# Middle pass: mask rows and third image transposed by DMA, blur matrix applied with corner matmuls

## The chip, the core and the metric

The kernel runs on one core of one Trainium2 chip. The metric is device time in microseconds (us). TensorE (PE) does matmuls and transposes, VectorE (DVE), ScalarE (ACT) and GpSimd (POOL) work on rows of SBUF and PSUM, and SyncE (SP) issues the transfers of the 16 DMA engines. The kernel before takes 6415.52 us, the median of three runs (6413.06 to 6416.44).

## What is computed

The input is 8192 images of 8 channels x 16 x 16. Four layers each add to the image a function of the group-normalised image: a product with a tensor-train matrix, a 3 x 3 convolution with batch norm and relu, a mask, and a second convolution with batch norm and relu. The change lies in the third and fourth:

```python
def blur(m):                                  # 7x7 Gaussian, each channel by itself
    return jax.lax.conv_general_dilated(m, kern, window_strides=(1, 1), padding=[(PAD, PAD), (PAD, PAD)], ...)
mask = jnp.clip(x, 0.0, 1.0)
for _ in range(NUM_ITERS):                    # 2
    filtered = blur(mask)
    local_mean_sq = blur(mask * mask)
    local_var = jnp.maximum(local_mean_sq - filtered * filtered, 0.0)
    edge_weight = jnp.exp(-local_var * 10.0)
    mask = edge_weight * filtered + (1.0 - edge_weight) * mask
return (mask > THRESHOLD).astype(x.dtype)     # 0.5
...
x = x + _L2_conv_ref(_gn(x))
x = x + _L3_conv_ref(_gn(x), L3_conv_lin_w, L3_conv_lin_b, L3_conv_gamma, L3_conv_beta)
```

## The kernel before

Batch norm needs statistics of all images, so the kernel makes three passes over 64 tiles of 128 images. Pass 1 does the first two layers up to the convolution's raw result, pass 2 (`pass_2`, the only one that the change touches) the rest of the second layer, the mask and the last convolution's raw result, pass 3 the last batch norm. Images and raw results go through DRAM between passes, 1 MB for each tile and tensor.

A tile has its images on the 128 partitions ("rows"). For the blur it has to stand with pixels on partitions. `mask` holds it so: two halves of 128 pixels (upper and lower 8 image rows), 8 channels, 128 images. The channels are worked in two groups `cg` of four, each iteration `it` likewise, so one tile has eight units `u = 4*it + 2*cg + o`, where `o` is the output half. For each unit (`unit`, L888) TensorE computes `f` = blur of the mask and `q` = blur of its square, each as two f32 matmuls of 128 x 128 weights with 512 columns, one for each input half. Then ScalarE squares `f` (`fsquare`, L989); VectorE takes the difference of `f` and mask (L1108, L1111) and the variance `q - f*f` (L1114), both in `differences`; ScalarE the weight Exp (`weigh`, L996); VectorE their product (`weighted`, L1121). After iteration 0 GpSimd adds the product to the mask (L857), after iteration 1 VectorE compares (`threshold`, L1134) and writes `over`, 0 or 1 in f16. f and q have two PSUM banks each, one for each `o`.

`over` goes back to rows by 16 TensorE transposes (L939), VectorE adds it to the image (L1149, the third image x3), takes statistics, ScalarE normalises (L1011, `x3hat`). Sixteen f32 transposes (L975) turn x3hat into PSUM, ScalarE copies the f16 high part out (L1081), VectorE subtracts to get the low part (`x3_low`, L1125). The convolution (`conv`, L918) multiplies these by band matrices in f16, three products for each, in four groups of 512 columns; ScalarE copies each group to `y3` (L1022) and VectorE takes its statistics (L1176).

The order is written out by hand. Each engine has a function `slot(t)` which does one step of several tiles: the mask of tile t, the transposes into pixels of t+1, relu and additions of t+2 and t+3, the addition and normalisation of x3 of t-1, and the convolution and y3 of t-2. Every engine works through its list in order and waits on semaphores; slots 3 to 58 are a loop of four slots a turn. SyncE's list matters as well: a slot there waits for and issues one transfer after the other. In TensorE's slot the four pairs of units stand between two pairs of convolution groups, the mask transposes and the two sets of transposes above; four PSUM banks are shared by convolution and all transposes.

Below are the functions that the diff touches, as they were before.

Of the kernel before, what the change touches and what calls it, by code (L numbers as in the profile page):

```python
# [23 lines left out]
F16 = mybir.dt.float16  # L24
ALU = mybir.AluOpType
# [682 lines left out]
def pass_2(nc, tiles, x1_d, y1_d, factor, offset, b_hi, b_lo, c_hi, c_lo, ident, ident16, x3_d, y3_d, stats_d):  # L708
# [9 lines left out]
    with ExitStack() as ctx:  # L718
# [16 lines left out]
        x3hat = sb("p2_x3hat", [P, FEAT])  # L735
# [4 lines left out]
        weight = sb("p2_weight", [P, 4, UNIT])  # L740

        step = sb("p2_step", [P, 8, UNIT])
        over = sb("p2_over", [P, 2, C, P], F16)
        x3T_hi, x3T_lo = sb("p2_x3T_hi", [P, W, P], F16), sb("p2_x3T_lo", [P, W, P], F16)
# [18 lines left out]
        ps = ps[2:] + ps[:2]  # L763
        rows_ps = [bank[:].bitcast(F16) for bank in ps[2:]]
# [18 lines left out]
        tr_over = sem("p2_tr_over")  # L783
        x3_done = sem("p2_x3_done")
        x3hat_done = sem("p2_x3hat_done")
        tr_x3, x3_hi_done, x3_lo_done = sem("p2_tr_x3"), sem("p2_x3_hi"), sem("p2_x3_lo")
# [16 lines left out]

        @block.sync
        def _(sp):
# [3 lines left out]
            def slot(t):  # L809
# [75 lines left out]
        def _(pe):  # L885
            pe.wait_ge(blur_in, 16)

            def unit(t, it, cg, o):  # L888
                u = 4 * it + 2 * cg + o

                need(pe, fsq_done, t.times(8, u - 1))
                need(pe, diff_done, t.times(8, u - 1))
                pe.wait_ge(mask_done if it else mask_in, t.times(4, 2 * cg + 2))
                for h in range(2):
                    last = nc.tensor.matmul(f_ps[o][:], blur[:, h, P * o:P * o + P], flat(part(mask, t.place(2), cg, h)),  # L895
                                            start=(h == 0), stop=(h == 1))
                last.then_inc(f_done, 1)
                need(pe, var_done, t.times(8, u - 1))
                pe.wait_ge(sq_done[it], t.times(2, cg + 1))
                for h in range(2):  # L900
                    last = nc.tensor.matmul(q_ps[o][:], blur[:, h, P * o:P * o + P], flat(part(sq, it, cg, h)),  # L901
                                            start=(h == 0), stop=(h == 1))
                last.then_inc(q_done, 1)

            def conv(t, n):

                if n >= 2 and exists(t + 1, tiles):
                    pe.wait_ge(mask_in, t.times(4, n + 5))
# [448 lines left out]
```

## Time and profile before

| | |
|---|---|
| median of 3 runs | 6415.52 us |
| the profiled execution | 6415.08 us, span 6413.3 us |
| PE busy | 5739.4 us (89%) |
| DVE busy | 3475.8 us (54%) |
| ACT busy | 2651.7 us (41%) |
| POOL busy | 2027.6 us (32%) |
| DMA queue q1 | 813.78 MB, 40.6% of 16 engines |
| f matmuls of the blur (L895) | 966.6 us in 2048 records of 594 ns |
| q matmuls of the blur (L901) | 962.5 us in 2048 records of 592 ns |

Busy time is the union of an engine's instructions, so it can be shorter than their number times their mean: matmuls overlap at their ends. The page's count of instructions is by records; an f32 matmul of the code leaves two. The page cuts the span into 40 slices of 160 us. Slices 1 to 20 are pass 1, 21 to 37 pass 2, and the last three pass 3, in which DMA is the busy part and TensorE has nothing to do.

### The profile page before, as it was taken

To read this page: it belongs to the slowest core of one execution; us is meant where nothing else is said; L and a number is where in the kernel's file an instruction comes from. 1 tells how busy PE (TensorE), PEld (TensorE's weight loads), DVE (VectorE), ACT (ScalarE), POOL (GpSimd) and SP (SyncE) were. 2 spreads that over 40 slices of the span, in tenths; PEclk is the share of its full clock that TensorE was granted. 3 is DMA by queue.
4 is the path that set the end of the run, shared out by engine and by line. 5 is a ranking of instruction groups with operands and counts; after the bars stand their busy time and mean duration, and the time that the engine had idled before them with its cause. 6 is when DMAs were issued, how large, how long until landed. Compare 5 with 4: busy or idle time off the path is not lost. (4 is left out here: it accounts for less than half of the span.)

```text
span 6413.3 us, 85204 instructions
## 1 busy us (share of the span) xinstructions
PE 5739.4 (89%) x28328; PEld 3036.1 (47%) x28328; DVE 3475.8 (54%) x6477; ACT 2651.7 (41%) x4163; POOL 2027.6 (32%) x2127
## 2 busy tenths in 40 slices
PE   7999999999999999999949999999999999997000
PEld 4454445444544445444525555555555555554000
DVE  5333333333333333333338888888888888886333
ACT  3111111111111111111127777777777777763777
POOL 2333333333433333333313333333333333331000
PEclk9999999999999999999979999999999999998555
DMA  2444434443443344434432333223333333321999
GB/s 55 100 111 120 100 99 108 119 104 99 106 119 106 99 104 118 109 100 103 112 109 93 112 107 111 106 106 106 106 106 106 106 109 110 110 86 70 420 425 405
DMA packets 662433, 817.47 MB, mean 127 GB/s; under 512 B 575496, under 2 KB 579848, under 8 KB 580104
## 3 DMA queue, kind: packets, MB, share of 16 engines
q1 hardware_dynamic: 662160, 813.78, 40.6%
q8 instruction: 177, 2.90, 0.2%
q14 instruction: 96, 0.79, 0.0%
HBM read 340.74 MB, written 338.69 MB: 106 GB/s over the span
## 5 line engine op out<-in xcount | busy, mean ns | idle before, releaser
L566 PE MATMUL p_tt<-tt_hi,p_xT_hi 128*128 128x512 f16 x4096 | 1553.1, 379 | 24.4 <-DMA p_xT_lo<-p_x_lo 19.6
L566 PE MATMUL p_tt<-tt_lo,p_xT_hi 128*128 128x512 f16 x4096 | 1552.9, 379 | 0.0
L566 PE MATMUL p_tt<-tt_hi,p_xT_lo 128*128 128x512 f16 x4096 | 1552.9, 379 | 0.0
L655 DVE SCALAR_TENSOR_TENSOR p_x<-p_tt,p_x 128x512 f32<-128x512 f32 x256 | 177.0, 692 | 1520.7 <-PE p_tt L566 1520.7
L895 PE MATMUL p_f<-p_mask,p_blur 128*128 128x512 f32 x2048 | 966.6, 594 | 0.9 <-ACT p_fsq L989 0.9
L901 PE MATMUL p_q<-p_sq,p_blur 128*128 128x512 f32 x2048 | 962.5, 592 | 1.0 <-ACT p_sq L1005 1.0
L599 ACT ACTIVATE p_x_hi<-p_hat 128x512 f16<-128x512 f32 x256 | 161.1, 629 | 1938.2 <-DVE p_hat L673 1927.2
L857 POOL TENSOR_TENSOR p_mask<-p_mask,p_step 128x512 f32<-128x512 f32 x256 | 326.8, 1277 | 1352.0 <-DVE p_step L1121 1350.2
L566 PEld LDWEIGHTS p_tt<-tt_hi,p_xT_hi 128*128 128x128 f16 x4096 | 400.9, 98 | 506.8 <-DMA p_xT_lo<-p_x_lo 19.9
L566 PEld LDWEIGHTS p_tt<-tt_hi,p_xT_lo 128*128 128x128 f16 x4096 | 400.9, 98 | 483.7 <-issue 0.7
L566 PEld LDWEIGHTS p_tt<-tt_lo,p_xT_hi 128*128 128x128 f16 x4096 | 400.9, 98 | 475.0 <-issue 0.6
L901 PEld LDWEIGHTS p_q<-p_sq,p_blur 128*128 128x128 f32 x2048 | 389.0, 190 | 491.1 <-issue 472.6
L528 POOL TENSOR_TENSOR p_x_var<-p_x_mv,p_eps 128x1 f32<-128x1 f32 x256 | 106.0, 414 | 1529.2 <-DVE p_x_mv L662 1529.2
L895 PEld LDWEIGHTS p_f<-p_mask,p_blur 128*128 128x128 f32 x2048 | 374.7, 190 | 400.4 <-issue 398.6
L610 ACT ACTIVATE p_x_hi<-p_hat 128x512 f16<-128x512 f32 x256 | 147.1, 621 | 702.7 <-DVE p_hat L646 702.7
L1121 DVE SCALAR_TENSOR_TENSOR p_step<-p_weight,p_step 128x512 f32<-128x512 f32 x512 | 339.5, 683 | 179.9 <-ACT p_weight L996 179.3
L989 ACT ACTIVATE p_fsq<-p_f 128x512 f32<-128x512 f32 x512 | 304.0, 594 | 310.2 <-PE p_f L895 310.2
L1243 ACT ACTIVATE p_relu<-p_y,offset,factor 128x256 f32<-128x256 f32 x512 | 370.2, 806 | 143.7 <-DMA p_y<-y_rows 143.7
L1016 ACT ACTIVATE p_relu<-p_y,offset,factor 128x256 f32<-128x256 f32 x512 | 391.7, 828 | 60.3 <-DMA p_y<-y_rows 55.4
L585 PE MATMUL p_cv<-conv_hi,p_x1T_hi 128*128 128x256 f16 (+2 forms) x1408 | 376.0, 279 | 19.2 <-ACT p_y L619 12.3
L585 PE MATMUL p_cv<-conv_lo,p_x1T_hi 128*128 128x256 f16 (+2 forms) x1408 | 385.2, 278 | 0.0
L585 PE MATMUL p_cv<-conv_hi,p_x1T_lo 128*128 128x256 f16 (+2 forms) x1408 | 375.2, 278 | 0.0
(119 smaller groups left out, 8946.1 us busy)
## 6 DMA issues: line engine op xcount, KB each, us to landing
x_rows<-p_x SPq DMA_DIRECT2D x128, 1024.0 KB, 6.2
y_rows<-p_y SPq DMA_DIRECT2D x128, 1024.0 KB, 4.1
p_y<-y_rows SPq DMA_DIRECT2D x128, 1024.0 KB, 7.0
p_x<-x_rows SPq DMA_DIRECT2D x128, 1024.0 KB, 7.4
p_x<-in_x_dram SPq DMA_DIRECT2D x64, 1024.0 KB, 8.5
out_dram<-p_relu SPq DMA_DIRECT2D x64, 1024.0 KB, 9.1
p_xT_hi<-p_x_hi SPq DMA_TRANSPOSE x256, 2.4
p_xT_lo<-p_x_lo SPq DMA_TRANSPOSE x256, 2.5
```

Of the source, the lines that this page charges most:

```text
L566: last = nc.tensor.matmul(tt_ps[n % 2][:], a[:, k, :], group(b[:, k, :], n), start=(k == 0 and i == 0), stop=(k == BLOCKS - 1 and i == 2))
L585: last = nc.tensor.matmul(cv_ps[n % 2][:, o:o + P * (j1 - j0)], a[:, w_in, :], b[:, P * j0:P * j1], start=(i == 0 and v == 0), stop=(i == ...
L599: act.activation(part_of(x1_hi, g), hat[:, (g + 1) % 2, :].rearrange("p (w k) -> p w k", w=W), ACT.Copy).then_inc(x1_hi_done, 1)
L610: act.activation(group(x_hi, g), hat[:, g % 2, :], ACT.Copy).then_inc(x_hi_done, 1)
L655: dve.scalar_tensor_tensor(group(x1[:], g).rearrange("p (n k) -> p n k", k=W), tt_ps[g % 2][:].rearrange("p (k n) -> p n k", k=W), 1.0 / T ...
L857: pool.tensor_tensor(m, m, step[:, u, :], ALU.add).then_inc(mask_done, 1)
L895: last = nc.tensor.matmul(f_ps[o][:], blur[:, h, P * o:P * o + P], flat(part(mask, t.place(2), cg, h)), start=(h == 0), stop=(h == 1))
L901: last = nc.tensor.matmul(q_ps[o][:], blur[:, h, P * o:P * o + P], flat(part(sq, it, cg, h)), start=(h == 0), stop=(h == 1))
L989: act.activation(fsq[:, u % 4, :], f_ps[o][:], ACT.Square).then_inc(fsq_done, 1)
L1016: return act.activation(relu[:, HW * c:HW * c + HW].rearrange("b (h w) -> b h w", w=W), ys[:, t.place(2), :, H * c:H * c + H].rearrange("b ...
L1121: dve.scalar_tensor_tensor(step[:, u, :], weight[:, u % 4, :], 1.0, step[:, u, :], ALU.min, ALU.mult).then_inc(step_done, 1)
L1243: last = act.activation(relu[:, t.place(4), HW * c:HW * c + HW].rearrange("b (h w) -> b h w", w=W), ys[:, t.place(4), :, H * c:H * c + H]. ...
```

## The change

Four things change in `pass_2`.

Mask rows: SyncE transposes `over` by two DMA transposes (8 blocks of 128 x 128 f16 each) into a new SBUF buffer `over_rows`; VectorE's addition reads that instead of PSUM.

Third image: ScalarE writes `x3hat` in the order pixel column, channel, row, reading x3 with a stride; ScalarE's high part and VectorE's low part are now taken in rows, and SyncE transposes both by one DMA transpose each (16 blocks). The convolution waits for both to land, once, ahead of its first group.

Blur: since a 7 x 7 blur reaches only three image rows into the other half, only a 64 x 64 corner of each cross matrix is not zero. The matmuls of a pair of units are now eight: f for both halves with the full matrix, then their two corners; then the same for q. The corners use different rows and columns of the array (`tile_position`).

Buffers: the weight's buffer goes, Exp writes over `var`. The convolution and the mask transposes use the four shared banks in another order, with their waits changed to match.

```diff
@@ sync
                 if exists(t - 1, tiles):
+                    sp.wait_ge(over_done, t.times(2))
+                    sp.sem_inc(turn_clear, 1)
+                    need(sp, x3_done, t.times(2, -2))
+                    sp.sem_inc(turn_clear, 1)
+                    for o in range(2):
+                        sp.dma_start_transpose(out=over_rows[:, :, o, :], in_=flat(over[:, o])).then_inc(over_in, 16)
                     sp.wait_ge(x3_done, t.times(2))
...
                     sp.dma_start(x3_d[t.times(1, -1)], x3[:]).then_inc(x3_stored, 16)
+                    sp.wait_ge(x3_lo_done, t.times(4))
+                    sp.sem_inc(turn_clear, 1)
+                    need(sp, conv_done, t.times(4, -4))
+                    sp.sem_inc(turn_clear, 1)
+                    for out, rows in ((x3T_hi, x3_hi), (x3T_lo, x3_lo)):
+                        sp.dma_start_transpose(out=out[:], in_=rows[:].rearrange("p w k -> p (w k)")).then_inc(x3T_in, 16)
                 if exists(t - 2, tiles):
                     sp.wait_ge(y3_done, t.times(4, -4))
@@ tensor
-            def unit(t, it, cg, o):
...
+            def blur_pair(t, it, cg):
+
+                u = 4 * it + 2 * cg
+                top, low = slice(0, P // 2), slice(P // 2, P)
+                m = [flat(part(mask, t.place(2), cg, h)) for h in range(2)]
+                s = [flat(part(sq, it, cg, h)) for h in range(2)]
                 pe.wait_ge(mask_done if it else mask_in, t.times(4, 2 * cg + 2))
...
+                for o in range(2):
+                    need(pe, fsq_done, t.times(8, u + o - 1))
+                    need(pe, diff_done, t.times(8, u + o - 1))
+                    nc.tensor.matmul(f_ps[o][:], blur[:, o, P * o:P * o + P], m[o], start=True, stop=False, skip_group_check=True)
+                nc.tensor.matmul(f_ps[0][low], blur[top, 1, P // 2:P], m[1][top], start=False, stop=True,
+                                 tile_position=(0, P // 2), skip_group_check=True).then_inc(f_done, 1)
+                nc.tensor.matmul(f_ps[1][top], blur[low, 0, P:P + P // 2], m[0][low], start=False, stop=True,
+                                 tile_position=(P // 2, 0), skip_group_check=True).then_inc(f_done, 1)
                 pe.wait_ge(sq_done[it], t.times(2, cg + 1))
...
+                for o in range(2):
+                    need(pe, var_done, t.times(8, u + o - 1))
+                    nc.tensor.matmul(q_ps[o][:], blur[:, o, P * o:P * o + P], s[o], start=True, stop=False, skip_group_check=True)
...
             def conv(t, n):
...
+                if n == 0:
+                    pe.wait_ge(x3T_in, t.times(32, 32))
                 steps = list(conv_steps(n))
                 for i, (w_in, j0, j1) in enumerate(steps):
-                    if w_in % 4 == 0 or i == 0:
-                        pe.wait_ge(x3_lo_done, t.times(4, max(n, w_in // 4) - 7))
@@ scalar
-                act.activation(weight[:, u % 4, :], var[:, u % 4, :], ACT.Exp, scale=-10.0).then_inc(weight_done, 1)
+                act.activation(var[:, u % 4, :], var[:, u % 4, :], ACT.Exp, scale=-10.0).then_inc(weight_done, 1)
...
+            def normalise_x3(t):
+                need(act, x3_lo_done, t.times(4))
+                act.wait_ge(rooted[1], t.times(1, 1))
+                for g in range(GROUPS):
+                    act.activation(part_of(x3hat, g), group(x3[:], g).rearrange("p (k w) -> p w k", w=W), ACT.Identity,
+                                   bias=shift[1][:, g:g + 1], scale=rstd[1][:, g:g + 1]).then_inc(x3hat_done, 1)
+
+            def high_x3(t):
+                need(act, x3T_in, t.times(32))
+                need(act, x3_lo_done, t.times(4))
+                for g in range(GROUPS):
+                    act.wait_ge(x3hat_done, t.times(4, g + 1))
+                    act.activation(part_of(x3_hi, g), part_of(x3hat, g), ACT.Copy).then_inc(x3_hi_done, 1)
@@ vector
+            def x3_low(t, g):
+                dve.wait_ge(x3_hi_done, t.times(4, g + 1))
+                need(dve, x3T_in, t.times(32))
+                dve.tensor_tensor(part_of(x3_lo, g), part_of(x3hat, g), part_of(x3_hi, g), ALU.subtract).then_inc(x3_lo_done, 1)
...
+                    dve.wait_ge(over_in, t.times(32))
                     for j in range(2):
-                        dve.wait_ge(tr_over, t.times(2, j - 1))
-                        dve.tensor_tensor(x3[:, 1024 * j:1024 * j + 1024], rows_ps[j],
-                                          xs[:, (t - 1).place(4), 1024 * j:1024 * j + 1024], ALU.add).then_inc(x3_done, 1)
+                        at = slice(FEAT // 2 * j, FEAT // 2 * j + FEAT // 2)
+                        dve.tensor_tensor(x3[:, at], over_rows[:].rearrange("p c o b -> p (c o b)")[:, at],
+                                          xs[:, (t - 1).place(4), at], ALU.add).then_inc(x3_done, 1)
```

TensorE, the last pair of units of a slot (iteration 1, group 1), before. `p_f` and `p_q` are the PSUM banks of f and q, `p_blur` the blur matrix:

```order
L975 MATMUL p_a<-ident,p_x3hat 128x128 x8
L73 REGISTER_ALU
L895 MATMUL p_f<-p_mask,p_blur 128x512 x2
L901 MATMUL p_q<-p_sq,p_blur 128x512 x2
L73 REGISTER_ALU
L895 MATMUL p_f<-p_mask,p_blur 128x512 x2
L901 MATMUL p_q<-p_sq,p_blur 128x512 x2
```

and in the changed kernel, where the last matmul of the convolution stands ahead of it:

```order
L942 MATMUL p_b<-conv_hi,p_x3T_lo 128x256
L73 REGISTER_ALU
L914 MATMUL p_f<-p_mask,p_blur 128x512
L73 REGISTER_ALU
L914 MATMUL p_f<-p_mask,p_blur 128x512
L915 MATMUL p_f<-p_mask,p_blur 64x512
L917 MATMUL p_f<-p_mask,p_blur 64x512
L922 MATMUL p_q<-p_sq,p_blur 128x512 x2
L923 MATMUL p_q<-p_sq,p_blur 64x512
L925 MATMUL p_q<-p_sq,p_blur 64x512
```

The unit with o = 0 had its f and its q before any matmul of the unit with o = 1. Now the first f bank is complete with L915, behind the full matmul of the second unit, and no q matmul stands before the last f matmul.

SyncE, from the y3 store of one slot to the x3 store of the next, before:

```order
L823 DMA y_rows<-p_y 128x2048 [waits p2_y3_done]
L825 ISA [waits p2_y3_stats]
L825 DMA y_stats<-p_y_st 128x48
L814 ISA [waits p2_relu_done]
L814 DMA p_y<-y_rows 128x2048
L816 REGISTER_ALU
L818 DMA p_x<-x_rows 128x2048 [waits p2_x3_done]
L820 ISA
L820 DMA x_rows<-p_x 128x2048
```

and in the changed kernel, where the two transposes of the third image stand ahead of the y3 store:

```order
L836 DMA_TRANSPOSE p_x3T_hi<-p_x_hi 128x16x128 [waits p2_x3_lo,p2_conv]
L836 DMA_TRANSPOSE p_x3T_lo<-p_x_lo 128x16x128
L839 DMA y_rows<-p_y 128x2048 [waits p2_y3_done]
L841 ISA [waits p2_y3_stats]
L841 DMA y_stats<-p_y_st 128x48
L818 ISA [waits p2_relu_done]
L818 DMA p_y<-y_rows 128x2048
L820 REGISTER_ALU
L825 DMA_TRANSPOSE p_over_rows<-p_over 128x8x128 [waits p2_over,p2_x3_done]
L825 DMA_TRANSPOSE p_over_rows<-p_over 128x8x128
L828 DMA p_x<-x_rows 128x2048 [waits p2_x3_done]
```

The mask rows' transposes stand behind the y3 store and the next load of y, and all three stand behind the third image's transposes.

## Rows read from the trace of the kernel before

**Rows 1.** Busy time in 4000:4400: us, PE, PEld, DVE, ACT, POOL (xinstructions), PEclk, DMA, GB/s.
```profile
4000.00:4400.00 400.00, 400.00 (x1804) 224.57 (x1803) 327.50 (x631) 285.58 (x448) 128.16 (x141) 1.00 0.31 108
```

**Rows 2.** TensorE in time order: start us, us, engine, line, out<-in, xcount.
```profile
4502.45 1.88 PE L895 MATMUL p_f<-p_mask,p_blur 128*128 128x512 f32 x4
...
4504.17 1.88 PE L901 MATMUL p_q<-p_sq,p_blur 128*128 128x512 f32 x4
...
4509.32 0.22 PE L918 MATMUL p_a<-conv_hi,p_x3T_hi 128*128 128x128 f16 x1
...
4513.08 1.06 PE L975 MATMUL p_b<-ident,p_x3hat 128*128 128x128 f32 x8
...
4514.89 1.88 PE L895 MATMUL p_f<-p_mask,p_blur 128*128 128x512 f32 x4
```

**Rows 3.** VectorE in time order, in square brackets the idle time before.
```profile
4494.85 2.35 DVE L1149 TENSOR_TENSOR p_x<-p_a,p_x 128x1024 f32<-128x1024 f16 x2
...
4501.14 0.66 DVE L1111 SCALAR_TENSOR_TENSOR p_step<-p_f,p_mask 128x512 f32<-128x512 f32 x1
...
4513.92 2.71 DVE L1176 BATCH_NORM_STATS2 p_y_st<-p_y 128x6 f32<-128x256 f32 x8 [3.93 <-ACT p_y L1022]
...
4516.54 0.68 DVE L1108 SCALAR_TENSOR_TENSOR p_step<-p_f,p_mask 128x512 f32<-128x512 f32 x1
...
4518.52 0.69 DVE L1114 SCALAR_TENSOR_TENSOR p_var<-p_q,p_fsq 128x512 f32<-128x512 f32 x1
...
4523.93 1.27 DVE L1125 TENSOR_TENSOR p_x3T_lo<-p_a,p_x3T_hi 128x512 f16<-128x512 f32 x2
...
4534.34 2.35 DVE L1149 TENSOR_TENSOR p_x<-p_a,p_x 128x1024 f32<-128x1024 f16 x2
```

**Rows 4.** ScalarE in time order, in the same slot.
```profile
4493.58 0.62 ACT L996 ACTIVATE p_weight<-p_var 128x512 f32<-128x512 f32 x1
...
4500.20 3.76 ACT L1016 ACTIVATE p_relu<-p_y,offset,factor 128x256 f32<-128x256 f32 x5
...
4505.11 2.92 ACT L1011 ACTIVATE p_x3hat<-p_x,p_shift,p_rstd 128x512 f32<-128x512 f32 x4
```

**Rows 5.** SyncE's queue at the end of the first pass.
```profile
3251.75 1.89 SPq L478 DMA_TRANSPOSE p_x1T_hi<-p_x_hi  x1
...
3253.68 2.57 SPq L478 DMA_TRANSPOSE p_x1T_lo<-p_x_lo  x1
...
3256.30 0.87 SPq L492 DMA_DIRECT2D y_rows<-p_y  x1
```

**Rows 6.** DMA issues of 3250:3275: xcount, KB, us to landing.
```profile
y_rows<-p_y SPq DMA_DIRECT2D x2, 1024.0 KB, 4.2
...
p_x1T_hi<-p_x_hi SPq DMA_TRANSPOSE x1, 4.5
...
p_x1T_lo<-p_x_lo SPq DMA_TRANSPOSE x1, 4.8
```

**Rows 7.** SyncE's queue in the middle pass.
```profile
4536.72 0.35 SPq L818 DMA_DIRECT2D p_x<-x_rows  x1
...
4537.27 0.35 SPq L820 DMA_DIRECT2D x_rows<-p_x  x1
```

**Rows 8.** DMA issues of 4000:4400, as in rows 6.
```profile
p_x<-x_rows SPq DMA_DIRECT2D x10, 1024.0 KB, 6.5
...
x_rows<-p_x SPq DMA_DIRECT2D x10, 1024.0 KB, 8.6
```

**Rows 9.** Busy time in three stretches of 1 us, columns as in rows 1.
```profile
3252.00:3253.00 1.00, 0.00 (x0) 0.00 (x0) 0.68 (x3) 0.29 (x1) 0.00 (x0) 1.00 0.04 7
...
3257.00:3258.00 1.00, 0.00 (x0) 0.00 (x0) 0.00 (x0) 0.00 (x0) 0.00 (x0) 0.50 1.36 319
...
3264.00:3265.00 1.00, 1.00 (x13) 0.81 (x11) 0.00 (x0) 0.00 (x0) 0.00 (x0) 1.00 0.00 0
```

**Rows 10.** The thresholds' tile: duration ns min/median/max, first and last start us, forms.
```profile
L1134 DVE SCALAR_TENSOR_TENSOR p_over<-p_mask,p_step x256: 675/681/686, 3382.4 to 5868.0; 128x512 f16<-128x512 f32 x128
```

More of the change, by code:

```diff
@@ L734, in pass_2 @@
         x3 = sb("p2_x3", [P, FEAT])
-        x3hat = sb("p2_x3hat", [P, FEAT])
+        x3hat = sb("p2_x3hat", [P, W, CH])
         mask = sb("p2_mask", [P, 2, 2, C, P])
@@ L802, in flat, with part_of @@
             return ap.rearrange("p c b -> p (c b)")
+        def part_of(rows, g):
+            return rows[:, :, CH // GROUPS * g:CH // GROUPS * g + CH // GROUPS]
         @block.sync
@@ L923, in slot @@
             def slot(t):
-                cur, nxt, prv, old = (exists(t + k, tiles) for k in (0, 1, -1, -2))
+                cur, nxt, old = (exists(t + k, tiles) for k in (0, 1, -2))
                 if cur:
-                    unit(t, 0, 0, 0)
-                    unit(t, 0, 0, 1)
+                    blur_pair(t, 0, 0)
                 if old:
-                    conv(t, 0)
-                    conv(t, 1)
-                if prv:
-                    for j in range(2):
-                        if old:
-                            pe.wait_ge(x3_lo_done, t.times(4, j - 5))
-                        pe.wait_ge(over_done, t.times(2, j - 1))
-                        for k in range(8):
-                            last = nc.tensor.transpose(rows_ps[j][:, P * k:P * k + P], over[:, k % 2, CG * j + k // 2, :], ident16)
-                        last.then_inc(tr_over, 1)
+                    conv(t - 2, 0)
+                    conv(t - 2, 1)
                 if cur:
-                    unit(t, 0, 1, 0)
-                    unit(t, 0, 1, 1)
+                    blur_pair(t, 0, 1)
                 if nxt:
@@ L959, in slot @@
                 if cur:
[L960 to L961 removed]
+                    blur_pair(t, 1, 0)
                 if old:
[L963 to L976 removed]
+                    conv(t - 2, 2)
+                    conv(t - 2, 3)
                 if cur:
[L978 to L979 removed]
+                    blur_pair(t, 1, 1)
             slots(pe, slot, -3, 3, tiles - 5, tiles + 1)
@@ L1005, in square, with normalise @@
                 act.activation(part(sq, it, cg), part(mask, t.place(2), cg), ACT.Square).then_inc(sq_done[it], 1)
-            def normalise(t, i, out, source, done):
-                act.wait_ge(rooted[i], t.times(1, 1))
+            def normalise(t):
+                need(act, tr_mask, t.times(4))
+                act.wait_ge(rooted[0], t.times(1, 1))
                 for g in range(GROUPS):
-                    last = act.activation(group(out, g), group(source, g), ACT.Identity, bias=shift[i][:, g:g + 1],
-                                          scale=rstd[i][:, g:g + 1])
-                last.then_inc(done, 1)
+                    last = act.activation(group(xhat[:], g), group(xs[:, t.place(4)], g), ACT.Identity, bias=shift[0][:, g:g + 1],
+                                          scale=rstd[0][:, g:g + 1])
+                last.then_inc(xhat_done, 1)
+            def normalise_x3(t):
[10 more added lines that the diff above has]
+                    act.activation(part_of(x3_hi, g), part_of(x3hat, g), ACT.Copy).then_inc(x3_hi_done, 1)
             def relu_y1(t, c):
```

81 lines of the change are left out of this document (25 added, 56 removed).

## The prediction

> **What bounds the kernel now.** I read the page's overview first: TensorE 89% busy, and the pass in the middle (slices 21 to 37 of 40) the only part that the change touches. Then one stretch of that pass by busy time: in 400 us TensorE is busy for 400.00, VectorE for 327.5, ScalarE for 285.6 [rows 1]. So the pass runs at TensorE's pace, and VectorE is the next limit. Then the pass in order of time. One slot (the loop's step for one tile) is 39.49 us, from one first addition of the third image to the next (4494.85 and 4534.34, [rows 3]). The first and last threshold give the same over the pass: 3382.4 to 5868.0 is 63 slots of 39.45 [rows 10].
>
> TensorE's row of four blur matmuls takes 1.72 from start to start (4502.45, 4504.17), and its last one ends 0.16 after the next has begun (1.88) [rows 2]. The profile splits each f32 matmul of the code into two records, so one matmul of the code is 0.86. Two convolution groups take 4513.08 - 4509.32 = 3.76, and the sixteen transposes of the third image 1.81 (to 4514.89) [rows 2].
>
> VectorE works strictly in program order, and two of its points close a ring through every slot. A is the start of the addition that takes the transposed mask rows. L is the end of the last low-part subtraction of the third image (4523.93 + 1.27 = 4525.20). Before: A to L 30.35, of which 3.93 is the wait for the fourth y3 copy; L to the next A 9.14 [rows 3].
>
> **The change part by part.** *What TensorE loses.* The transposes of mask rows and third image go (1.81 for the second alone). Of 32 blur matmuls a slot, 16 become corner matmuls of 64 x 64 weights with the same 512 columns. No row shows a matmul on part of the array. Price from both sides: as long as any other, 0.86, one behind the other; or the two corners of a pair wholly side by side. I take the middle: an f32 matmul passes twice (two records of 0.43), the instructions issue in order, so the second corner's first pass can lie beside the first corner's second pass, and a pair of corners costs 3 x 0.43 = 1.29. A slot is then 8 x (1.72 + 1.29) + 7.52 + some 1.8 for the mask transposes = 33.4 on TensorE. That alone would take 6 us off; but then TensorE is no longer what sets the slot, and the ring through A and L does.
>
> *L to A, by the queue.* SyncE's list now has, in order: the two x3T transposes (after L), the y3 store, the statistics, the next y load, and only then the two transposes of the mask rows. The nearest case is the last tile of the first pass, where the same two 16-block transposes start with idle DMAs: the first is issued at 3251.75, the second at 3253.68 and lands 4.8 later (3258.48), the 1 MB store issued at 3256.30 lands 4.2 later (3260.50) [rows 5, 6]. From the first issue that is 6.7 for x3T and 8.75 for the store. The next 1 MB lands 2.7 later: of two issued at 4536.72 and 4537.27 one takes 6.5 and the other 8.6 [rows 7, 8]. The mask rows are 16 blocks, half of x3T; the second 16 blocks of [rows 5, 6] land 3258.48 - 3256.25 = 2.2 behind the first. Sum: 0.1 + 8.75 + 2.7 + 2.2 = **13.8**, where 9.14 was. The second threshold, for which SyncE waits, is six instructions behind L, two in 1.27 [rows 3], so done at L + 3.8; the y load is issued at about L + 6, and the threshold hides.
>
> *L to A, by the convolution.* The weight Exp of the second unit stands on ScalarE behind both y3 copies, and VectorE's use of it stands ahead of A. x3T landed 6.8, convolution 3.76 + 0.16, the copy as long as the Exp, 0.6, Exp 0.62, product 0.69 [rows 4] = 12.6. So even where the mask rows come early, L to A is 12.6. I take 13.8.
>
> *A to L.* VectorE's work is 30.35 - 3.93 = 26.4; the additions and subtractions keep their sizes, and the mere move of their operands from PSUM to SBUF I price at zero (an end of -0.1 each would be 0.5 a slot). Two waits come in. (a) The f matmuls of a pair now stand together: the second may only start once VectorE has read the bank of the previous pair's second unit. In the pair of iteration 1, group 0, that is the difference at 4501.14, so at A + 6.95 [rows 3]. Then 0.86 + 1.29 (f) + 3.01 (q) + 3.76 (convolution) + 0.76 (drain and copy) gives the y3 copy at A + 16.6, where VectorE, freed of the wait, would be at 4509.99, A + 15.1. Part of this 1.5 is ScalarE: x3hat now reads with a stride of 16. relu reads strided, 256 columns in 3.76 / 5 = 0.75, and x3hat 512 unstrided in 2.92 / 4 = 0.73 [rows 4], so I allow up to 1.2 for each of four. (b) The last pair of the slot. Before, unit 6 had its own f and q matmuls long done: from the difference of unit 5 to the variance of unit 6 it is 4518.52 - 4516.54 = 1.98 [rows 3]. Now unit 6 is complete only after f of unit 7, which waits for that same difference, and its q stands behind all four f: 0.68 + 0.05 + 0.86 + 1.29 + 3 x 0.86 + 0.16 = 5.6. That adds 3.65. A to L = 26.4 + 1.5 + 3.65 = **31.55**.
>
> *Sum.* 31.55 + 13.8 = 45.35, against 39.45.
>
> *The clock.* TensorE has finished its last pair about 2.2 after L (its f waits for the last difference, a variance and four subtractions before L, so L - 3.0; then 5.2) and stands until x3T lands at L + 6.9: 4.7 us idle in each slot, where it had none. In the same wait for two transposes at the end of the first pass TensorE is idle at 3252 with the granted clock still 1.00, and idle at 3257 with 0.50 (1.2 GHz); it can work again from 3258.5 (landed), and at 3264 the clock is back at 1.00 (2.4 GHz) [rows 6, 9]. A fall costs about 5.5 x 0.5 = 2.75 of matmul time; 1.55 of it shows in L to A (12.6 + 2.75 = 15.35 for 13.8), and about 1.0 in A to L, 2.5 in all. I take it in one slot of three, 0.8.
>
> 46.2 - 39.45 = 6.7; 62 slots run in full overlap, 415 us; the tail has the DMA path in place of TensorE transposes, some 10 more. The profiled execution itself took 6415.1 (span 6413.3, 1.8 around it); 6415.1 + 425 = **6840**, and the median of the runs, 6415.5, stands the same.
>
> The Trainium skill bears on the corners. TensorEngine Tiling (Array Packing), Key Properties, says that different tiles execute weight loads and matmuls in parallel; by that the corners of a pair would be wholly hidden in each other, 3 x 0.43 less on the ring and about 6760. The same list says that changing the tiling mode drains TensorE, which speaks against this change: every blur group changes it twice. If a drain is the 0.16 that a matmul row shows beyond the next start, an estimate is some 0.8 a slot, 50 us. No row of this case shows either.
>
> **The rivals.** *1, the corners run one after the other:* for it, no two matmuls of the full array overlap by more than the 0.16; 1.3 more on the ring (46.65) but a shorter idle stretch, so no fall of the clock: 7.2 x 62 + 10, 6870. *2, the clock falls in each slot:* for it, the idle stretch is as long as those that end in 0.50; against it, they are few. 47.85, so 6946. *3, corners side by side and mask rows early:* the 16 DMA engines are at 0.31 [rows 1] and may take the small packets first; the convolution path of 12.6 is left, 42.85, so 6636. *4, faster:* everything new is hidden. Mechanism: x3T and mask rows land before VectorE asks, at L + 9.14, and f and q of unit 6 are ready; then VectorE's 26.4 + 9.14 = 35.6 sets the slot, 3.9 less, 6173. It decides at the ring: faster needs the two waits (a, b) plus the extra of L to A to stay under 3.93. Against it: the convolution path alone takes 3.5 of them.
>
> **How the numbers follow.** Forecast 0.40, rival 1 0.20, rival 2 0.17, rival 3 0.15, rival 4 0.05, and 0.03 that the pieces balance out. A difference of 0.2%, 13 us, is what can be told from none. Faster 0.05, same 0.03, slower 0.92. Ends: below, rival 3 with a little of (b) back, 6665; above, serial corners with the clock falling in most slots (46.65 + 1.6), 6985.
>
> **What would show it.** Right: a slot of 45 to 47; in the waits VectorE idle for some 4.5 before the addition of mask rows, released by the DMA of the mask rows; a new wait of 3 to 4 between unit 5's difference and unit 6's variance, for TensorE; TensorE idle for x3T; mask rows landing over 6 us after their issue. The starts of the two corner matmuls tell 0 from 0.43 and 0.86 apart. Wrong: mask rows landed before L + 9, or a slot under 39.5.

## The result, and the profile after

The kernel after takes 7118.08 us (median of four runs, 7112.48 to 7131.41), the kernel before 6415.98 on the same chip (four runs, 6413.06 to 6418.51). The ratio is 1.1097, with a 95% interval of 1.1078 to 1.1117: 702 us slower, where 425 was forecast. The sign was right, the size was not, and the time lies 133 us above the range. Below, a time with a range in brackets is the median of four runs; every other time of an experiment is a single run.

First the busy times of one stretch of the middle pass. Columns: the stretch (from:to) and its length, then the busy time of PE, PEld, DVE, ACT and POOL (with instructions), the granted TensorE clock, the DMA share, GB/s.

```profile
4000.00:4400.00 400.00, 308.42 (x1153) 124.27 (x1152) 264.75 (x495) 239.86 (x350) 103.51 (x112) 0.87 0.42 115
```

TensorE is busy for 308 of 400 us, where it was for 400.00 [rows 1]; VectorE for 265 instead of 327.5. Nothing is full any more, and the granted clock is 0.87. The thresholds say what a slot costs over the whole pass. Columns: durations, then first and last start.

```profile
L1140 DVE SCALAR_TENSOR_TENSOR p_over<-p_mask,p_step x256: 681/684/686, 3384.2 to 6547.4; 128x512 f16<-128x512 f32 x128
```

6547.4 - 3384.2 = 3163.2 is 63 slots of 50.2, where [rows 10] gave 39.45. The 10.76 more for each of 63 slots are 678 of the 702 us; the rest is nearly all behind the last threshold.

One slot on VectorE in order of time. Columns: start, duration, engine, line, operation, count, and in brackets the idle time before it and what ended it.

```profile
4802.37 2.78 DVE L1157 TENSOR_TENSOR p_x<-p_over_rows,p_x 128x1024 f32<-128x1024 f16 x2 [0.78 <-DMA p_over_rows<-p_over]
...
4819.46 2.71 DVE L1184 BATCH_NORM_STATS2 p_y_st<-p_y 128x6 f32<-128x256 f32 x8 [1.15 <-ACT p_y L1033]
4822.08 0.68 DVE L1114 SCALAR_TENSOR_TENSOR p_step<-p_f,p_mask 128x512 f32<-128x512 f32 x1
4822.67 0.68 DVE L1120 SCALAR_TENSOR_TENSOR p_var<-p_q,p_fsq 128x512 f32<-128x512 f32 x1
4827.20 0.69 DVE L1114 SCALAR_TENSOR_TENSOR p_step<-p_f,p_mask 128x512 f32<-128x512 f32 x1 [3.85 <-ACT p_fsq L987]
4829.49 0.69 DVE L1120 SCALAR_TENSOR_TENSOR p_var<-p_q,p_fsq 128x512 f32<-128x512 f32 x1 [1.59 <-PE p_q L925]
...
4833.70 2.49 DVE L1132 TENSOR_TENSOR p_x_lo<-p_x3hat,p_x_hi 128x512 f16<-128x512 f32 x4
...
4849.92 0.69 DVE L1127 SCALAR_TENSOR_TENSOR p_step<-p_var,p_step 128x512 f32<-128x512 f32 x1 [6.41 <-ACT p_var L993]
4851.45 2.72 DVE L1157 TENSOR_TENSOR p_x<-p_over_rows,p_x 128x1024 f32<-128x1024 f16 x2 [0.84 <-DMA p_over_rows<-p_over]
```

This is the ring of the prediction. A is 4802.37, L is 4833.70 + 2.49 = 4836.19, the next A is 4851.45. Two of the waits that were forecast stand in it: 3.85 and 1.59 between the difference of unit 5 (4822.08) and the variance of unit 6 (4829.49), and ahead of A 6.41 for the Exp behind the convolution, then 0.84 for the mask rows. [rows 3] has the same points in a slot of 39.49.

The same slot on TensorE: f and q matmuls of the slot's last pair (iteration 1, group 1), from 4829.39 on the f matmuls of the next tile's first pair (iteration 0, group 0), then the first matmul of the convolution. An f32 matmul of the code leaves two records.

```profile
4818.62 1.02 PE L914 MATMUL p_f<-p_mask,p_blur 128*128 128x512 f32 x2
4822.90 2.05 PE L914 MATMUL p_f<-p_mask,p_blur 128*128 128x512 f32 x2 [3.25 <-DVE p_step L1114]
...
4826.47 1.98 PE L922 MATMUL p_q<-p_sq,p_blur 128*128 128x512 f32 x4
4828.38 0.64 PE L923 MATMUL p_q<-p_sq,p_blur 64*64 64x512 f32 x1
4828.39 0.64 PE L925 MATMUL p_q<-p_sq,p_blur 64*64 64x512 f32 x1
4828.86 0.59 PE L923 MATMUL p_q<-p_sq,p_blur 64*64 64x512 f32 x1
4828.87 0.59 PE L925 MATMUL p_q<-p_sq,p_blur 64*64 64x512 f32 x1
4829.39 1.13 PE L914 MATMUL p_f<-p_mask,p_blur 128*128 128x512 f32 x2
4833.33 2.04 PE L914 MATMUL p_f<-p_mask,p_blur 128*128 128x512 f32 x2 [2.82 <-DVE p_step L1114]
...
4843.14 0.39 PE L942 MATMUL p_a<-conv_hi,p_x3T_hi 128*128 128x256 f16 x1 [3.34 <-DMA p_x3T_lo<-p_x_lo]
```

The two corners of a pair start 0.01 apart (4828.38 and 4828.39, then 4828.86 and 4828.87): they run wholly side by side. Look at the two rows `x2` with 2.05 and 2.04: the same two records took 1.02 at 4818.62. Each stands behind a wait for VectorE, of 3.25 and 2.82. The granted clock of single microseconds there (columns as in the first view):

```profile
4822.00:4823.00 1.00, 0.10 (x1) 0.13 (x1) 1.00 (x3) 0.00 (x0) 0.00 (x0) 0.84 0.03 8
4823.00:4824.00 1.00, 1.00 (x2) 0.37 (x2) 0.35 (x1) 0.00 (x0) 0.00 (x0) 0.50 0.00 0
4833.00:4834.00 1.00, 0.67 (x1) 0.50 (x2) 1.00 (x3) 0.18 (x1) 0.00 (x0) 0.50 0.00 0
4834.00:4835.00 1.00, 1.00 (x2) 0.00 (x0) 1.00 (x3) 1.00 (x2) 0.00 (x0) 0.50 0.00 0
4843.00:4844.00 1.00, 0.86 (x4) 0.57 (x5) 0.51 (x1) 0.00 (x0) 0.41 (x1) 0.58 0.94 393
```

0.50 is TensorE's lower level, 1.2 GHz. It falls in both waits, and once more at the end of the wait of 3.34 for the third image (0.58 at 4843). From 4838.25 on SyncE issues these (queue rows; start, time to issue):

```profile
4838.25 2.54 SPq L836 DMA_TRANSPOSE p_x3T_lo<-p_x_lo  x1
4840.89 0.88 SPq L839 DMA_DIRECT2D y_rows<-p_y  x1
...
4842.49 1.00 SPq L818 DMA_DIRECT2D p_y<-y_rows  x1
4843.75 5.61 SPq L825 DMA_TRANSPOSE p_over_rows<-p_over  x2
```

And over 4000 to 4400 the transfers land this long after their issue (columns: engine, operation, count, KB each, median us):

```profile
y_rows<-p_y SPq DMA_DIRECT2D x8, 1024.0 KB, 4.9
p_y<-y_rows SPq DMA_DIRECT2D x8, 1024.0 KB, 7.1
p_over_rows<-p_over SPq DMA_TRANSPOSE x16, 6.5
...
p_x3T_lo<-p_x_lo SPq DMA_TRANSPOSE x8, 5.0
```

The y load lands at 4842.49 + 7.1 = 4849.6, that is L + 13.4, and the mask rows just ahead of A, L + 15.2.

I cut the slot at the prediction's points, as the mean of the slots between 4000 and 4830 us (16 in the kernel after), for each kernel from its VectorE rows. "Difference 5" is the start of the difference of unit 5, "variance 6" that of the variance of unit 6:

| us a slot | A to y3 statistics | to difference 5 | to variance 6 | to L | L to A | slot | time |
|---|---|---|---|---|---|---|---|
| before | 19.09 | 2.63 | 1.96 | 6.68 | 9.14 | 39.5 | 6416 |
| forecast | 16.6 | 2.63 | 5.6 | 6.7 | 13.8 | 45.35 (+0.8) | 6840 |
| after | 17.45 | 2.63 | 7.65 | 6.70 | 15.57 | 50.0 | 7118 |

### The profile page after: what moved, and what is told of

The parts are those of the page before. It is cut to its first block and busy times, and to the rows that moved or that the text cites. A ratio compares the mean times of both kernels' runs of the same rounds, so it can differ in the third digit from the quotient of the medians.

```text
span 7115.2 us, 81158 instructions
## 1 busy us (share of the span) xinstructions
PE 5690.6 (80%) x26280; PEld 2616.2 (37%) x26280; DVE 3522.3 (50%) x6477; ACT 2783.8 (39%) x4163; POOL 2039.5 (29%) x2127
## 5 line engine op out<-in xcount | busy, mean ns | idle before, releaser
L914 PE MATMUL p_f<-p_mask,p_blur 128*128 128x512 f32 x1024 | 632.1, 713 | 517.8 <-DVE p_step L1114 385.2
L922 PE MATMUL p_q<-p_sq,p_blur 128*128 128x512 f32 x1024 | 572.7, 686 | 0.0
L1127 DVE SCALAR_TENSOR_TENSOR p_step<-p_var,p_step 128x512 f32<-128x512 f32 x512 | 339.7, 684 | 345.7 <-ACT p_var L993 345.4
L1120 DVE SCALAR_TENSOR_TENSOR p_var<-p_q,p_fsq 128x512 f32<-128x512 f32 x512 | 349.9, 683 | 253.0 <-PE p_q L925 253.0
L914 PEld LDWEIGHTS p_f<-p_mask,p_blur 128*128 128x128 f32 x1024 | 176.7, 211 | 760.6 <-issue 756.9
L942 PE MATMUL p_a<-conv_hi,p_x3T_hi 128*128 128x256 f16 (+2 forms) x704 | 236.6, 340 | 243.4 <-DMA p_x3T_lo<-p_x_lo 243.4
L993 ACT ACTIVATE p_var<-p_var 128x512 f32<-128x512 f32 x512 | 312.9, 624 | 269.1 <-DVE p_var L1120 269.1
```

Source lines behind the costliest of these rows:

```text
L914: nc.tensor.matmul(f_ps[o][:], blur[:, o, P * o:P * o + P], m[o], start=True, stop=False, skip_group_check=True)
L922: nc.tensor.matmul(q_ps[o][:], blur[:, o, P * o:P * o + P], s[o], start=True, stop=False, skip_group_check=True)
L942: last = nc.tensor.matmul(ps[n][:, at:at + P * (j1 - j0)], a[:, w_in, :], b[:, P * j0:P * j1], start=(i == 0 and v == 0), stop=(i == len(s ...
L993: act.activation(var[:, u % 4, :], var[:, u % 4, :], ACT.Exp, scale=-10.0).then_inc(weight_done, 1)
L1120: dve.scalar_tensor_tensor(var[:, u % 4, :], q_ps[o][:], 1.0, fsq[:, u % 4, :], ALU.mult, ALU.subtract).then_inc(var_done, 1)
L1127: dve.scalar_tensor_tensor(step[:, u, :], var[:, u % 4, :], 1.0, step[:, u, :], ALU.min, ALU.mult).then_inc(step_done, 1)
```

## The experiments

All ran beside the kernel before, whose median lay between 6415.6 and 6417.5 each time.

### Each half alone

The first keeps both DMA paths and takes the blur back to full matrices, unit by unit:

```diff
-            def blur_pair(t, it, cg):
+            def unit(t, it, cg, o):
...
+                for h in range(2):
+                    last = nc.tensor.matmul(f_ps[o][:], blur[:, h, P * o:P * o + P], flat(part(mask, t.place(2), cg, h)),
+                                            start=(h == 0), stop=(h == 1))
...
+            def blur_pair(t, it, cg):
+                unit(t, it, cg, 0)
+                unit(t, it, cg, 1)
```

> The changed kernel with the blur as it was before: f and q of one unit, then of the next, full 128 x 128 matmuls (32 a slot); the DMA transposes stay. Theory A (three separate causes: the f-first pairing, the queue, the clock falling in TensorE's waits): the wait of unit 6 for unit 5's difference goes, A to L falls from 34.6 to about 28, L to A stays near 15.3 (queue), so a slot of 43.3 and some 6655 us; the granted clock falls once a slot, in the wait for x3T, not three times. Theory B (the DMA transposes are all of it): 7100 as the changed kernel. Theory C (they are harmless, the blur pairing is all of it): 6415.

It took 6746.61, 331 slower than before. A slot is 44.4: difference 5 to variance 6 is back at 1.79, L to A stays at 15.36. So the whole of the DMA part is in L to A, 6.2 a slot, less 1.2 that A to the y3 statistics gets back. (The two additions take 3.3 there for 2.35, so without that it would get back more.) That this is the work of the transposes that TensorE no longer has is likely and not shown.

The second is the kernel before with the blur of after:

```diff
-                    unit(t, 0, 1, 0)
-                    unit(t, 0, 1, 1)
+                    blur_pair(t, 0, 1)
...
```

> The kernel before with only the blur changed to pairs with f first and corner matmuls; TensorE transposes as before. Theory A: A to L grows by the wait between unit 5's difference and unit 6's variance (7.4 where 2.0 was, with the clock fallen; 5.0 without), L to A stays near 9.5: slot 41 to 42.5, 6510 to 6600 us. Theory B: TensorE has less work, so VectorE's list of 35.6 sets the slot, faster than before, about 6200. Theory C: 7000 or more.

It took 6628.23, 213 slower, and beyond the upper end of what I expected. L to A is 8.88, difference 5 to variance 6 is 5.87, so wait (b) exists without any DMA in play. The two halves add up to 544, and together they cost 702. Most of what is beyond the sum, some 2.5 a slot, stands between difference 5 and variance 6: 7.65 with both parts, where the blur alone had 5.87. The granted clock is lower with both as well: 0.93 in the first experiment, 0.97 in the second, 0.88 in the kernel after (3500 to 5500 us).

### The clock

The kernel after with more f32 matmuls for TensorE in its three waits (they write banks whose contents are overwritten afterwards):

```diff
+            def keep_busy(bank, count):
+                for _ in range(count):
+                    nc.tensor.matmul(bank[:], blur[:, 0, 0:P], blur[:].rearrange("p h n -> p (h n)"),
+                                     start=True, stop=True, skip_group_check=True)
...
+                    if o == 0 and it == cg:
+                        keep_busy(f_ps[0], 3 if it else 3)
...
+                    keep_busy(ps[0], 4)
```

> The changed kernel with filler matmuls (f32, the blur matrix on itself, 0.86 us each, into a bank that is free and overwritten next) where TensorE stands: three ahead of f of pair (1,1), three ahead of f of pair (0,0), four ahead of the convolution's wait for x3T. The results are unchanged. Clock theory: granted clock back to 1.00 over the slot, unit 5's difference to unit 6's variance from 7.4 to about 5, A to L down by some 2.3, L to A unchanged since the mask rows' landing ends it: slot 47.9, about 6975 us. Rival (the clock falls are off the path): 7118 or, if a filler is late, more.

7039.02, 79 faster than after. Its row of the stretch 3500 to 5500:

```profile
3500.00:5500.00 2000.00, 1784.56 (x6781) 739.43 (x6780) 1337.04 (x2540) 1225.83 (x1797) 523.10 (x573) 0.96 0.44 118
```

Clock 0.96, and difference 5 to variance 6 is 5.87, exactly that of the second experiment. So of the 7.65, 1.78 is the slow clock. The gain is smaller than 1.78 x 63 = 112, since A to the y3 statistics grew by 0.8. The clock is behind that too. Now it falls in a pair that has no fillers ahead of it (iteration 1, group 0), in 11 of 16 slots. One of them, from the second f of that pair to the y3 statistics, behind a wait of 2.82 for VectorE:

```profile
4044.97:4057.60 12.63, 12.63 (x49) 5.39 (x50) 8.19 (x18) 8.28 (x11) 9.60 (x10) 0.75 0.24 96
```

In the slots without the fall the same stretch takes 9.56. L to A did not move, 15.6: it ends with the mask rows, for which VectorE waits 2.6 in each slot, and there the clock does not decide.

### SyncE's order

The kernel after with the y3 store ahead of the wait for the low part, and the mask transposes ahead of the y load:

```diff
-                if exists(g, tiles):
-                    need(sp, relu_done, t.times(1, 3))
-                    sp.dma_start(ys[:, g.place(2)].rearrange("p w k -> p (w k)"), y1_d[g.times(1)]).then_inc(y_in[g.place(2)], 16)
                 if exists(t - 1, tiles):
...
+                if exists(g, tiles):
+                    need(sp, relu_done, t.times(1, 3))
+                    sp.dma_start(ys[:, g.place(2)].rearrange("p w k -> p (w k)"), y1_d[g.times(1)]).then_inc(y_in[g.place(2)], 16)
...
+                if exists(t - 2, tiles):
+                    sp.wait_ge(y3_done, t.times(4, -4))
+                    sp.dma_start(y3_d[t.times(1, -2)], y3[:].rearrange("p w k -> p (w k)")).then_inc(y3_stored, 16)
...
```

> The changed kernel with SyncE's list in another order: y3 store and statistics ahead of the wait for x3's low part, mask rows' transposes ahead of the next y load. Queue theory: the mask rows land some 5 us earlier (L + 10), and L to A falls only to the convolution path (x3T landed 7.1, convolution at fallen clock 5.3, copy, Exp, product: 14.4), from 15.6: slot 1.1 shorter, about 7050 us. Also the y3 copies no longer wait for the previous y3 store, which takes 4 us from single slots. Rival (the queue is not what holds the mask rows): unchanged, 7118.

6979.25, 139 faster than after; L to A fell from 15.57 to 13.84, now set by the convolution: VectorE never waits for the mask rows. In 7 of 16 slots, in which the granted clock is 1.00 in the convolution, it is 12.7; in the others, at 0.55 to 0.64, it is 14.3 to 15.0. But a new cost came up in the addition itself. VectorE's rows of it, and GpSimd's of the same moment, both from the order of time:

```profile
4502.15 1.27 POOL L875 TENSOR_TENSOR p_mask<-p_mask,p_step 128x512 f32<-128x512 f32 x1 [22.23 <-DVE p_step L1129]
...
4505.78 3.43 DVE L1159 TENSOR_TENSOR p_x<-p_over_rows,p_x 128x1024 f32<-128x1024 f16 x2
4505.94 2.19 POOL L875 TENSOR_TENSOR p_mask<-p_mask,p_step 128x512 f32<-128x512 f32 x1 [2.52 <-DVE p_step L1129]
```

Two additions take 3.43 in every slot, in after 2.36 to 3.43 and 2.68 in the mean, and in before 2.35 [rows 3]; GpSimd's mask update takes 2.19 beside them and 1.27 alone. GpSimd has all its operands in SBUF in this kernel. In before the addition, one of whose operands was in PSUM, took the same everywhere, though GpSimd's update ran beside the first of the two in each slot (durations in ns: least, median, greatest):

```profile
L1149 DVE TENSOR_TENSOR p_x<-p_a,p_x x102: 1212/1215/1218, 3507.5 to 5483.3; 128x1024 f32<-128x1024 f16 x102
```

Now both operands are in SBUF, and the same row reads 1217/1756/2299 in this experiment. The Trainium skill (SBUF — State Buffer, "SBUF: two separate sides") says that VectorE with two SBUF inputs and a GpSimd instruction that reads SBUF exclude each other for a whole instruction. The trace agrees in the main: one after the other the three would take 2.43 + 1.27 = 3.70, and they took 3.43; GpSimd's update ends at 4508.13, and the second addition 1.08 behind it, nearly the whole of the 1.21 that it takes alone.

The same with four fillers ahead of the convolution:

```diff
+                    keep_busy(ps[0], 4)
```

> The run with SyncE's other order, and four filler matmuls of 0.86 us ahead of the convolution's wait for x3T, so that the convolution runs at the full clock. If the convolution path ends L to A there: L to A from 13.84 to some 12.7, slot 46.7, about 6910 us. If it is still a transfer: unchanged, 6979.

6959.83, 20 less than the fourth; between two single runs that is little (four runs of the kernel after lie 19 apart), and the slot's parts say more: L to A is 13.2 in the mean and 12.9 to 13.0 in most slots, with the clock at 1.00 in the convolution of each, against the 12.6 that the prediction worked out for the convolution path. A to L did not get shorter, as it would have if the clock ahead of the convolution mattered there.

### The order of the differences

Wait (b), and the waits of TensorE for VectorE, exist since the second f of a pair waits for a difference that VectorE does after a variance. Here both differences of a pair, and both squares of ScalarE, come ahead of the variances:

```diff
-                    differences(t, 1, 1, 0)
+                    difference(t, 1, 1, 0)
+                    difference(t, 1, 1, 1)
+                    variance(t, 1, 1, 0)
...
-                    differences(t, 1, 1, 1)
+                    variance(t, 1, 1, 1)
```

> The changed kernel with only the order of VectorE and ScalarE altered: the differences of both units of a pair (which free both f banks) stand together ahead of their variances, and the squares of both units likewise; in the last pair unit 5's difference stands ahead of the y3 statistics. Pairing theory (f of the second unit waits for a late difference): the wait between difference and variance of 7.65 goes, A to L from 34.5 to some 29, L to A stays 15.6 as the queue sets it: slot 44.6, about 6780 us; granted clock falls once a slot. Rival (the queue and the clock set the slot whatever the order): above 7000.

6750.51, 368 faster than after, and within 4 of the first experiment, which has no pairs at all. So with this order the pairs cost nothing, and as long as the DMA paths set the slot they give nothing either. A to L is 28.8. What is left is in the waits (columns: who waited for whom, us in total, times, longest), stretch 3500 to 5500:

```profile
ACT p_y L1033 <- PE p_a L942: 396.3, 90, 7.5
DVE p_step L1130 <- ACT p_var L993: 375.1, 45, 8.8
...
PE p_a L942 <- DMA p_x3T_lo<-p_x_lo: 327.8, 45, 7.7
```

TensorE waits 7.3 for x3T in each of 45 slots. The blur finishes early, and the DMA path has nothing left to hide behind.

### Both kinds of fix, and none of the DMA

The first of these puts the early differences and SyncE's order together, moves convolution groups 0 and 1 behind the second blur pair (so that TensorE has work while x3T is on its way), the y3 copies with them, and two Exps ahead:

```diff
+                    blur_pair(t, 0, 1)
...
-                if cur:
-                    blur_pair(t, 0, 1)
```

> All repairs on the changed kernel: early differences, SyncE's other order (y3 store early, mask rows ahead of the y load), the first two convolution groups behind the blur pair (0,1), their y3 copies behind the weight Exps on ScalarE, and Exps of units 4 and 5 ahead of the squares of 6 and 7. L to A is then the mask rows' own transfer behind x3T: 4 to wait for the threshold, landed at about L + 9 to 10; A to L 26.5 to 28. Slot 36 to 38, 6240 to 6330 us. If the transfers hold L to A at 13 or more, 40 to 41 and 6450 to 6500.

6249.52 (6247.75 to 6251.9, ratio 0.974, 0.9724 to 0.9756). A slot is 36.3, and VectorE is the fullest engine now:

```profile
3500.00:5500.00 2000.00, 1820.72 (x8033) 781.97 (x8034) 1837.26 (x3416) 1648.58 (x2425) 698.34 (x770) 1.00 0.57 160
```

So the change of this case is worth 2.6% once the orders of four engines are adapted to it. What each of these orders gives was not measured one by one.

The other is the kernel before, with the corner matmuls and the early differences, and all transposes still on TensorE:

```diff
-                    unit(t, 0, 1, 0)
-                    unit(t, 0, 1, 1)
+                    blur_pair(t, 0, 1)
...
-                    differences(t, 0, 1, 0)
+                    difference(t, 0, 1, 0)
+                    difference(t, 0, 1, 1)
+                    variance(t, 0, 1, 0)
```

> The kernel before (TensorE transposes) with corner pairs and with the differences and squares of a pair standing together. Pairing theory: TensorE has 33 to 36 us of work in a slot, VectorE's list of some 35.6 with its Exp waits sets it; A to L 27 to 28.5, L to A 8.9: slot 36.5 to 37.5, about 6260 us, faster than the kernel before. Rival (a pair costs more than the early difference gives back): 6500 or more.

**6181.19** (6179.28 to 6181.88), ratio 0.9632 (0.9616 to 0.9648): the fastest of all. Its row for 3500 to 5500:

```profile
3500.00:5500.00 2000.00, 1987.87 (x9996) 947.92 (x9992) 1870.75 (x3480) 1566.63 (x2471) 714.08 (x786) 1.00 0.34 118
```

TensorE is nearly full again and at 1.00, with slots of 35.6. Against the second experiment (6628.23) only the order of VectorE's and ScalarE's instructions differs, and that is 447 us.

To see whether the gain is the corners' or the order's, the same kernel with full cross matrices:

```diff
-                nc.tensor.matmul(f_ps[0][low], blur[top, 1, P // 2:P], m[1][top], start=False, stop=True,
-                                 tile_position=(0, P // 2), skip_group_check=True).then_inc(f_done, 1)
+                nc.tensor.matmul(f_ps[0][:], blur[:, 1, 0:P], m[1], start=False, stop=True, skip_group_check=True).then_inc(f_done, 1)
...
```

> The kernel before with the differences standing together and the blur in pairs, but the cross parts as full 128 x 128 matmuls (32 full ones a slot) instead of corners. If the corners are what frees TensorE (a pair of corners 1.0, a pair of full ones 1.72): 39.5 of work in a slot again, TensorE sets it, 6415 to 6450 us. If the order alone gave the gain: 6181 as with corners.

6419.64: no gain, so pairs and order without the corners give nothing. The 238 us between the two are the corners', 3.8 a slot. Whether the DMA transposes would pay beside the orders of this kernel was not tried: the kernel of 6249.52 differs from it in the convolution's place too.

Last, the adapted kernel with DMA for the third image alone; the mask rows go back to TensorE:

```diff
-                    for o in range(2):
-                        sp.dma_start_transpose(out=over_rows[:, :, o, :], in_=flat(over[:, o])).then_inc(over_in, 16)
...
+                        pe.wait_ge(over_done, t.times(2, j - 1))
+                        for k in range(8):
+                            last = nc.tensor.transpose(rows_ps[j][:, P * k:P * k + P], over[:, k % 2, CG * j + k // 2, :], ident16)
```

> The run with all repairs, but with the mask rows transposed by TensorE (0.9 us a slot) as in the kernel before, while the third image stays with the DMA. The addition then waits for no transfer: L to A from 9.89 to about 7.2 (as with TensorE transposes), A to L stays 26.4: slot 33.7, about 6080 us. Rival: the x3T transfer is still on the path through the convolution, slot 36 and 6250 us as before; or the second bank pair shared again by mask rows and mask transposes adds a wait, 35 to 36.

A miss: 6369.52 (6367.99 to 6369.86, ratio 0.9926, 0.991 to 0.9943), 120 us slower than with both DMA paths, where I expected 170 faster. TensorE around the mask transposes:

```profile
4500.54 0.62 PE L956 MATMUL p_b<-ident,p_over 128*128 128x128 f16 x8
4504.85 1.01 PE L956 MATMUL p_b<-ident,p_over 128*128 128x128 f16 x8 [3.69 <-DVE p_over L1155]
4505.65 3.07 PE L909 MATMUL p_f<-p_mask,p_blur 128*128 128x512 f32 x4
4508.66 0.64 PE L910 MATMUL p_f<-p_mask,p_blur 64*64 64x512 f32 x1
4508.66 0.64 PE L912 MATMUL p_f<-p_mask,p_blur 64*64 64x512 f32 x1
...
4509.66 1.98 PE L917 MATMUL p_q<-p_sq,p_blur 128*128 128x512 f32 x4
```

L to A did fall, from 9.88 to 7.75, as expected. But the transposes stand in TensorE's list ahead of a blur pair and wait 3.69 for the threshold; the pair behind them starts late and, with the granted clock at 0.50 for most of it, takes 3.07 for four records instead of 1.88. The wait stands in each of the 52 slots of 3500 to 5500, 190.7 us in all. A to the y3 statistics is 20.5 instead of 16.55. I had asked what VectorE waits for and not what stands behind the waiting transposes.

## Why the prediction was right or wrong

*What bounds it.* Right: the ring through A and L set the slot, not TensorE's amount of work. The terms without a new wait came out as forecast (2.63 and 6.70).

*Wait (b), difference 5 to variance 6.* The mechanism was right: with the clock up it is 5.87 (second and third experiment), forecast 5.6. That it came so near has some luck in it: the corners in it are shorter than forecast (1.01 for 1.29) and the full matmuls beside them longer (1.91 for 1.72). With the clock down it is 7.65.

*The clock.* This is the step that failed in its mechanism. The prediction looked for idle time only between L and the landing of x3T, and took one fall in three slots, 0.8. In the slot shown the clock falls three times, and two of these falls lie in TensorE's waits for VectorE's differences, one in wait (b) and one in the first pair of the next tile. The prediction had both as the times at which the f matmuls start (its L - 3.0 is the second; it came at L - 2.86); it did not ask how long TensorE stands there (3.25 and 2.82). Between difference 5 and variance 6 the clock costs 1.78 a slot, and in A to the y3 statistics another 0.4 (below), 2.2 for the 0.8. Rival 2, a fall in each slot at 6946, was nearer than the forecast. The case at the end of the first pass [rows 6, 9] had shown a fall in an idle stretch of over 4; no row that the prediction rests on showed that one of about 3 does as well.

*L to A.* The other step that failed, by its size: forecast 13.8, measured 15.57. The queue was right in kind: in 14 of the 16 slots VectorE waits for the mask rows last. But the wait of some 4.5 for them that the prediction named as its sign is 0.84 in the slot shown, since the Exp behind the convolution, at the slow clock, comes at L + 13.7 and holds VectorE for 6.41 before. The third image landed as forecast (the convolution starts at 4843.14, L + 6.95, for 6.9). The y3 store landed at L + 9.6 for a forecast 8.85, the y load 3.8 behind it for 2.7, the mask rows 1.8 behind that for 2.2. The prices came from idle or other queues [rows 5 to 8]; why they are longer here no run shows. Taking the queue's part away left 13.84 (fourth experiment), keeping TensorE busy too about 13.0, so the convolution's path of 12.6 was the close second that the prediction named.

*The operands' move from PSUM to SBUF*, priced at zero: wrong. The two additions take 2.68 in the mean instead of 2.35, and up to 3.43 where GpSimd's update falls on them. The strided x3hat took 4.76 for four, 1.19 each, and the 1.2 allowed for it held.

*A to the y3 statistics.* 0.85 more than forecast. The additions are 0.33 of it, since they put off the difference for which the second f of iteration 1's first pair waits. The clock is 0.4. From that f to the y3 statistics the prediction added up 9.68; in 12 of the 16 slots it is 9.56 to 9.65, and in the other four 11.0 to 11.2. One of each kind (columns as in the first view; 0.85 and 1.00 are the granted clock):

```profile
4159.25:4170.46 11.21, 11.21 (x49) 4.78 (x49) 8.12 (x18) 8.27 (x11) 9.18 (x10) 0.85 0.28 107
4411.38:4420.94 9.56, 9.56 (x49) 4.41 (x49) 8.09 (x17) 8.31 (x11) 7.54 (x10) 1.00 0.35 132
```

TensorE is busy throughout in both, with the same records, and only the clock differs.

*The corners.* The forecast of 1.29 for two lay between "one behind the other" and "side by side". They are side by side: 4828.38 to the next f at 4829.39 is 1.01. Parallel execution, as the Trainium skill has it (TensorEngine Tiling (Array Packing), Key Properties), is thus what the trace shows. The same list's drain at a change of mode fits it too, though no run separates it: 1.01 instead of 0.86, and four full records take 1.91 from start to start (4826.47 to 4828.38) instead of 1.72, so 0.34 for each group, some 2.7 a slot. The prediction's estimate of 0.8 a slot was a slip: two changes in each of eight groups at its 0.16 are 2.6. The group as a whole was 2.92 for a forecast 3.01.

*The sum.* 0.85 + 2.05 + 1.77 = 4.7 a slot beyond the 45.35, of which the 0.8 for the clock had covered a part. Over the pass 678 for 415, and 24 outside it for 10: that is the 277 between forecast and result. Neither failed step alone takes the time out of the range: by the prediction's 62 slots the clock's 2.2 in place of 0.8 makes some 6925, and L to A at 15.57 some 6950; both make some 7035. (The range's upper end, 48.25 a slot, is 6971 by that sum and not 6985.) Rival 4's question, what would be needed to be faster, had its answer right: with both waits shortened (the early differences and the queue, and the convolution moved) 6249 was reached, near its 6173.

## What to carry to other kernels

Work that is taken off the busiest engine gives time only if no ring of waits through the other engines is as long: add up the ring first, and the idle time that each new wait leaves to TensorE next, since in the kernel after such waits cost it the clock as well (in the kernel of 6249.52, which is not full either, it kept 1.00). If instructions of one engine are grouped in another way (both f of a pair), the engine that frees their buffers has to be grouped alike; that order was worth 447 us here. With it the corner matmuls gave 238; the same pairs with corners cost 213 without it. Ask of every instruction that waits what stands behind it in its engine's list.

## What was not expected of the hardware

- TensorE's clock falls to 0.50 in waits as short as 2.82 and 3.25 us, three times in the slot shown, when the engine had been at work before and after them. The length of the wait alone does not tell: in iteration 1's first pair it fell behind waits of 1.75, 1.76, 2.92 and 2.93, and not behind one of 2.91 and eleven of 1.62 to 1.75. In the fourth experiment waits of 3.11 to 3.18 ahead of the convolution were followed by 1.00 there in four slots and by 0.56 or 0.57 in four.
- Two 64 x 64 f32 matmuls of 512 columns on opposite corners take 1.01 together, from their start to that of the next full matmul, where one full matmul takes 0.86; a full matmul pair beside them grows from 1.72 to 1.91.
- Two VectorE additions with both operands in SBUF go from 2.36 to 3.43 when a GpSimd addition falls on them, and that one from 1.27 to 2.19. With one operand in PSUM they stayed at 2.35, and GpSimd's at 1.28.
- ScalarE read 512 columns with a stride of 16 in 1.19 us, where it takes 0.73 without.
